# Mixing parts of a tile summed in PSUM with channels on partitions, two heads' errors sharing 32 columns

## What was changed

The three parts of a tile are summed in PSUM, in `obank`, with channels on partitions: the carried matmuls swap their operands and open the sum, `y` is added to it by two matmuls against the identity (`attended`), and the heads' products are added behind that (`apply`). Channels of two neighbouring heads share one block of 32 partitions of `obank`. So the errors of two heads lie in one strip of 96 columns: 16 of the first head, 32 of zeros, 16 of the second at column 48, and zeros again; each head's stationary operand is a window of 32 columns of it, with the other head's half zero. ScalarE copies the finished sum once into `ysumt`, and the projection follows in the same tile. The transposes back and of the sum, the copy `y2t` and the adds `yi` and `ysum` are gone. `inner` is issued two tiles ahead, behind the update of the state.

```diff
@@ -1416,6 +1416,7 @@
     NT = OWN // P
     OUTS = 4
     GH = P // D
+    EW = MROWS + D
 
     def place(h):
         k, r = divmod(h // 2, MBLOCKS)
@@ -1431,18 +1432,14 @@
         res = sb("mres", [P, NT, C])
         den = [sb(f"den{i}", [P, H]) for i in range(2)]
         y = [sb(f"y{i}", [P, H, D]) for i in range(2)]
-        e = [sb(f"e{i}", [P, H, PAD]) for i in range(2)]
+        e = [sb(f"e{i}", [P, H // 2, 2 * EW]) for i in range(2)]
         am = [sb(f"am{i}", [P, NQ, QH, P]) for i in range(2)]
         snew = [sb(f"snew{i}", [P, C]) for i in range(2)]
-        y2t = [sb(f"y2t{i}", [P, NQ * P]) for i in range(2)]
-        yi = [sb(f"yi{i}", [P, H, D]) for i in range(2)]
-        ysum = [sb(f"ysum{i}", [P, H, D]) for i in range(2)]
         ysumt = [sb(f"ysumt{i}", [P, CB, P]) for i in range(2)]
         outt = [sb(f"outt{i}", [P, C]) for i in range(OUTS)]
         abank = [ctx.enter_context(nc.psum_tensor(f"abank{i}", [P, QH, P], FP32)) for i in range(NQ)]
         ybank = ctx.enter_context(nc.psum_tensor("ybank", [P, CH], FP32))
-        zbank = ctx.enter_context(nc.psum_tensor("zbank", [P, CH], FP32))
-        obank = ctx.enter_context(nc.psum_tensor("obank", [P, NQ, P], FP32))
+        obank = ctx.enter_context(nc.psum_tensor("obank", [P, CB, CH], FP32))
         kbank = ctx.enter_context(nc.psum_tensor("kbank", [P, CH], FP32))
 
         e_cleared = sem("e_cleared")
@@ -1454,15 +1451,10 @@
         a_done = steps["m_a"]
         am_done = steps["m_am"]
         i_done = steps["m_i"]
-        yi_done = steps["m_yi"]
         o_done = steps["m_o"]
-        y2t_done = steps["m_y2t"]
         s_done = steps["m_s"]
         snew_done = steps["m_snew"]
         state_done = steps["m_state"]
-        z_done = steps["m_z"]
-        ysum_done = steps["m_ysum"]
-        w_done = steps["m_w"]
         ysumt_done = steps["m_ysumt"]
         p_done = steps["m_p"]
         out_done = steps["m_out"]
@@ -1483,7 +1475,8 @@
 
 
                 def turn(k):
-                    pe.wait_ge(out_done, START + k - 2)
+                    pe.wait_ge(y_done, START + k)
+                    pe.wait_ge(out_done, START + k - 1)
                     for q in range(NQ):
                         last = nc.tensor.transpose(ybank[:, P * q:P * (q + 1)], mix.yraw[:, q, span(k)], ident[:, :])
                     last.then_inc(yt_done, 1)
@@ -1502,55 +1495,47 @@
 
                 def carried(k):
                     pe.wait_ge(state_done, START + k)
-                    pe.wait_ge(yi_done, START + k)
-                    pe.wait_ge(snew_done, START + k)
+                    pe.wait_ge(ysumt_done, START + k)
                     for g in range(CB):
-                        last = nc.tensor.matmul(kbank[:, P * g:P * (g + 1)], mix.qa[:, g, span(k)],
-                                                state[:, P * g:P * (g + 1)], start=True, stop=True)
+                        last = nc.tensor.matmul(obank[:, g, 0:P], state[:, P * g:P * (g + 1)],
+                                                mix.qa[:, g, span(k)], start=True, stop=False)
                     last.then_inc(i_done, 1)
 
 
+                def attended(k):
+                    pe.wait_ge(y_done, START + k + 1)
+                    for g in range(CB):
+                        nc.tensor.matmul(obank[:, g, 0:P],
+                                         y[k % 2][:, GH * g:GH * (g + 1), :].rearrange("p h d -> p (h d)"),
+                                         ident[:, :], start=False, stop=False)
+
+
                 def apply(k):
-                    pe.wait_ge(y2t_done, START + k)
                     pe.wait_ge(e_done, START + k + 1)
                     pe.wait_ge(am_done, START + k * NQ + NQ)
                     for h in range(H):
-                        q, j = divmod(h, QH)
                         a, i = place(h)
-                        last = nc.tensor.matmul(obank[PAD * j:PAD * (j + 1), q, :], e[k % 2][:, h, :],
-                                                am[k % 2][:, a, i, :], start=True, stop=True)
+                        rows = slice(MROWS * a, MROWS * (a + 1))
+                        last = nc.tensor.matmul(obank[rows, h // GH, 0:P],
+                                                e[k % 2][:, h // 2, MROWS * (h % 2):MROWS * (h % 2 + 1)],
+                                                am[k % 2][:, a, i, :], start=False, stop=(h % 2 == 1))
                     last.then_inc(o_done, 1)
 
-                def turn_back(k):
-                    pe.wait_ge(y2t_done, START + k + 1)
-                    pe.wait_ge(ysumt_done, START + k)
-                    for q in range(NQ):
-                        last = nc.tensor.transpose(zbank[:, P * q:P * (q + 1)], y2t[k % 2][:, P * q:P * (q + 1)],
-                                                   ident[:, :])
-                    last.then_inc(z_done, 1)
-
 
                 def update(k):
-                    pe.wait_ge(yi_done, START + k + 1)
+                    pe.wait_ge(snew_done, START + k)
+                    errors = e[k % 2][:, :, :].rearrange("p a (b x) -> p a b x", x=EW)
                     for g in range(CB):
-                        last = nc.tensor.matmul(kbank[:, C + P * g:C + P * (g + 1)],
-                                                mix.ka[:, k, P * g:P * (g + 1)],
-                                                e[k % 2][:, GH * g:GH * (g + 1), 0:D], start=True, stop=True)
+                        last = nc.tensor.matmul(kbank[:, C + P * g:C + P * (g + 1)], mix.ka[:, k, P * g:P * (g + 1)],
+                                                errors[:, GH // 2 * g:GH // 2 * (g + 1), :, 0:D],
+                                                start=True, stop=True)
                     last.then_inc(s_done, 1)
 
-                def turn_sum(k):
-                    pe.wait_ge(ysum_done, START + k + 1)
-                    for g in range(CB):
-                        last = nc.tensor.transpose(
-                            zbank[:, P * g:P * (g + 1)],
-                            ysum[k % 2][:, GH * g:GH * (g + 1), :].rearrange("p h d -> p (h d)"), ident[:, :])
-                    last.then_inc(w_done, 1)
-
-
-                def project(k, ahead):
+
+                def project(k):
                     pe.wait_ge(w_loaded, 16)
                     pe.wait_ge(ysumt_done, START + k + 1)
-                    pe.wait_ge(y_done, START + k + 1 + ahead)
+                    pe.wait_ge(y_done, START + min(k + 2, NT))
                     pe.wait_ge(out_done, START + k)
                     for g in range(CB):
                         last = nc.tensor.matmul(ybank[:, 0:C], ysumt[k % 2][:, g, :], w_proj[:, g, :],
@@ -1559,22 +1544,17 @@
 
                 turn(0)
                 inner(0)
+                inner(1)
                 for k in range(NT):
-                    if k + 1 < NT:
-                        inner(k + 1)
                     carried(k)
+                    attended(k)
                     apply(k)
                     if k + 1 < NT:
                         turn(k + 1)
-                    if k:
-                        turn_sum(k - 1)
-                    if k + 1 < NT:
                         update(k)
-                    turn_back(k)
-                    if k:
-                        project(k - 1, 1 + (k + 1 < NT))
-                turn_sum(NT - 1)
-                project(NT - 1, 0)
+                    if k + 2 < NT:
+                        inner(k + 2)
+                    project(k)
 
             @block.gpsimd
             def _(pool):
@@ -1586,7 +1566,9 @@
                     pool.wait_ge(mix.vnext_loaded, 16)
                     pool.wait_ge(y_done, START + k + 1)
                     pool.wait_ge(s_done, START + k - 1)
-                    nc.gpsimd.tensor_tensor(e[k % 2][:, :, 0:D], y[k % 2][:, :, :],
+                    pool.wait_ge(o_done, START + k - 1)
+                    nc.gpsimd.tensor_tensor(e[k % 2][:, :, :].rearrange("p a (b x) -> p (a b) x", x=EW)[:, :, 0:D],
+                                            y[k % 2][:, :, :],
                                             mix.vnext[:, k, :].rearrange("p (h d) -> p h d", d=D),
                                             ALU.subtract).then_inc(e_done, 1)
 
@@ -1603,30 +1585,21 @@
 
             @block.scalar
             def _(act):
-                def back(k):
+                def both(k):
                     act.wait_ge(o_done, START + k + 1)
-                    act.wait_ge(z_done, START + k - 1)
-                    nc.scalar.activation(y2t[k % 2][:, :], obank[:, :, :].rearrange("p q t -> p (q t)"),
-                                         ACT.Copy).then_inc(y2t_done, 1)
-
-                def both(k):
-                    act.wait_ge(w_done, START + k + 1)
                     act.wait_ge(p_done, START + k - 1)
-                    nc.scalar.activation(ysumt[k % 2][:, :, :].rearrange("p g t -> p (g t)"), zbank[:, 0:C],
-                                         ACT.Copy).then_inc(ysumt_done, 1)
```

(51 more changed lines are left out.)

## What the kernel has to compute

```python
y = jnp.einsum('bhts,bhsd->bhtd', attn, v)
e = v[:, :, 1:, :] - y[:, :, :-1, :]
...
qa = -jax.nn.leaky_relu(-q2 * scale, negative_slope=LEAKY_SLOPE)
ka = jax.nn.sigmoid(MA_K * (k2 * scale))
w = jnp.einsum('bhtd,bhsd->bhts', qa, ka)
w = jnp.tril(w)
y2 = jnp.einsum('bhts,bhsd->bhtd', w, e)
...
return merge(y) @ W_proj + merge(y2) @ W_proj
```

## Baseline

| | |
|---|---|
| time, median of 3 runs | 570.07 us (569.53 to 570.76) |
| the profiled execution's own time | 569.67 us |
| its span on the slowest core | 568.0 us (cores 563.3 to 568.0) |
| TensorE busy (matmul) | 499.3 us, 88% |
| VectorE busy | 453.5 us, 80% |
| ScalarE busy | 331.3 us, 58% |
| GpSimd busy | 50.6 us, 9% |

### Profiler output for the unedited kernel

One profiled execution on the slowest core, in us unless ns is written; L12 is line 12 of the kernel. 1 busy time (PEld: TensorE's weight loads), 2 busy tenths in 40 slices (PEclk: granted clock), 3 DMA queues, 4 the chain that ended last, 5 costly groups with the idle time before them and its releaser, 6 DMA issues. The chain is left out here.

```text
span 568.0 us, 11075 instructions; the slowest of 8 cores (563.3 to 568.0 us)
## 1 busy us (share of the span) xinstructions
PE 499.3 (88%) x4124; PEld 199.3 (35%) x4124; DVE 453.5 (80%) x1194; ACT 331.3 (58%) x420; POOL 50.6 (9%) x106
## 2 busy tenths in 40 slices
PE   0969997897899999999999999999998998787995
PEld 0545765232323222322222222222223223326774
DVE  3387274986899999999999999999999982517773
ACT  1165533564457676686777677687787878580111
POOL 1720000200010100030000000000000001202220
PEclk9979999577889999999999999999999999998999
DMA  7228841062003400001513000000000003402001
GB/s 202 94 87 209 187 149 37 1 94 59 20 20 58 76 20 20 2 18 32 82 48 104 2 1 1 2 1 3 2 1 2 1 0 96 148 2 76 10 21 48
DMA packets 29160, 28.91 MB, mean 51 GB/s; under 512 B 3505, under 2 KB 28338, under 8 KB 29106
## 3 DMA queue, kind: packets, MB, share of 16 engines
q1 hardware_dynamic: 26626, 24.26, 18.0%
q10 hardware_dynamic: 1840, 1.84, 1.1%
q0 software_dynamic: 640, 2.10, 1.0%
HBM read 16.52 MB, written 11.54 MB: 49 GB/s over the span
## 5 line engine op out<-in xcount | busy, mean ns | idle before, releaser
L1317 ACT ACTIVATE prob<-score 128x1024 f32<-128x1024 f32 (+3 forms) x320 | 271.7, 897 | 124.3 <-PE score L1188 69.2
L1342 DVE TENSOR_REDUCE pmax<-slot 128x1 f32<-128x512 f32 x384 | 239.4, 682 | 7.7 <-PE slot L1153 7.4
L1153 PE MATMUL slot<-kst,qst 64*128 64x512 f16 (+3 forms) x640 | 188.7, 368 | 25.3 <-DVE pmax L1337 7.2
L1181 PE MATMUL score<-qst,kst 64*128 64x512 f16 (+3 forms) x640 | 151.5, 356 | 2.5 <-ACT prob L1317 2.1
L1204 PE MATMUL acc<-prob,val 128*17 128x512 f32 (+3 forms) x1280 | 151.9, 547 | 0.2 <-ACT yraw L1298 0.2
L1153 PEld LDWEIGHTS slot<-kst,qst 64*128 64x128 f16 x640 | 50.4, 95 | 207.3 <-DVE pmax L1342 126.0
L1337 DVE CUSTOM_DVE_ANT_0 sums<-slot,mask_qk 128x256 bf16<-128x256 f32 (+3 forms) x256 | 111.0, 485 | 5.3 <-PE slot L1153 2.8
L1181 PEld LDWEIGHTS score<-qst,kst 64*128 64x128 f16 x640 | 38.2, 95 | 22.9 <-ACT prob L1317 11.5
L1188 PE MATMUL score<-mask_kq,pick 64*128 64x64 f16 x512 | 44.5, 196 | 0.0
L1188 PEld LDWEIGHTS score<-mask_kq,pick 64*128 64x128 f16 x512 | 34.8, 99 | 11.4 <-issue 1.6
L1204 PEld LDWEIGHTS acc<-prob,val 128*17 128x17 f32 x1280 | 21.6, 96 | 36.5 <-issue 31.7
(11 more groups left out here) (158 smaller groups left out, 367.3 us busy)
## 6 DMA issues: line engine op xcount, KB each, us to landing
kst<-k_scratch SPq DMA_DIRECT2D x24, 128.0 KB, 4.4
qst<-q_scratch SPq DMA_DIRECT2D x24, 128.0 KB, 6.3
x_all<-x_in SPq DMA_DIRECT2D x4, 512.0 KB, 10.6
xn_scratch<-xn SPq DMA_DIRECT2D x4, 512.0 KB, 6.3
q_scratch<-part SPq DMA_DIRECT2D x8, 256.0 KB, 3.9
k_scratch<-part SPq DMA_DIRECT2D x8, 256.0 KB, 3.2
y_scratch<-yt POOLq DMA_DIRECT2D x8, 256.0 KB, 2.3
earlier_yraw<-y_scratch SPq DMA_DIRECT2D x4, 512.0 KB, 4.3
```

The costliest lines, as they stand in the source:

```text
L1153: last = nc.tensor.matmul(slot[w % SLOTS][:, at:at + wd], qst[c % BUFS][rows_of(h), column(n, h), P * i:P * (i + 1)], kst[seg][rows_of(h), ...
L1181: last = nc.tensor.matmul(score[half][:, e, 0:wd], keys, qst[c % BUFS][rows_of(h), column(n, h), t0:CH], start=True, stop=not diag)
L1317: nc.scalar.activation(prob[(2 * b + half) % (2 * PROBS)][:, :, 0:wd], score[half][:, :, 0:wd], ACT.Exp, scale=by).then_inc(exp_done, 1)
L1342: last = nc.vector.tensor_reduce(dst, src, AX.X, ALU.max)
```

## On the chip

Run time went down by 1.4%.

The changed kernel takes 563.26 us (median of 4 executions, 561.92 to 565.59) beside 570.41 us before; the ratio is 0.9864, with a 95% interval of 0.9831 to 0.9896. That is 7.2 us less by the medians, between 5.9 and 9.6 us less by the interval. The forecast of 566.3 us had the side right, but the time lies under its range, 564.5 to 572.0 us. The profiled execution took 562.38 us.

The account below looks back on a forecast made before the run. TensorE was taken to bound the last stage; 0.47 us a tile over seven tiles (3.3 us) plus 1.1 us at the end made 4.4 us, cut to 3.8 for handoffs: 570.07 to 566.3 us, range 564.5 to 572.0 us.

Parts of the forecast that it names:

- that TensorE bounds the kernel: Last stage: the chain of waits runs over TensorE's matmuls almost without a gap, one tile taking 5.99 us.
- the other engines' work beside it is worth nothing: Two adds on VectorE and one copy on ScalarE, taken away by the change, gain nothing by themselves.
- 0.47 us a tile: Net TensorE saving per tile, 0.97 us removed against 0.50 us added; over seven tiles 3.3 us.
- the sum ends at the last add: End of the kernel: last tile's path from carried matmuls to last add, 6.2 us; nothing counted behind it.
- That VectorE's work stays shorter than the new period: Steady tiles: VectorE's work for a tile fits the shortened period, so no new wait is expected.
- The removed transposes and issue: TensorE, per tile: transposes back 0.63 us, those of the sum 0.22 us, issue 0.12 us, together 0.97 us.
- The own part: TensorE, per tile: two added 128x128 products against the identity, 0.45 us by the rows, taken as 0.50 us.
- the forecast of 1.1 us: Last tile: one copy, two sets of transposes and one add leave its path; the projection before only moves; 1.1 us saved.
- The 0.6 us set aside for new handoffs: Whole sum: 3.8 us taken off instead of 4.4 us, to allow for new handoffs.
- The strongest rival: Apply matmuls: two heads in a row on one 32-column block double apply, 0.8 us more a tile, about 572 us; slower 0.32.

## Afterwards

### Why the prediction had the side right and the gain too small

**The main cause.** The kernel gained 7.2 us, 5.9 to 9.6 by the interval: by the traces 4.0 us in the six tiles between the first and the last, 2.3 us in the last tile and 1.1 us behind the last add. The largest piece comes from the four of the six tiles that ran at the full period before; such a steady tile fell from 5.99 to 5.15 us because two things came together: 0.48 us less of TensorE work, net of the own part, and the projection moved behind the inner products. With only the projection moved, the kernel before went to 5.62 us a tile. With everything else of the change and the projection at its early place, a tile stayed at 5.99 us. Both together give 5.15. So the removed transposes won nothing in a steady tile until the order was changed as well; the move alone was worth 0.37 us a tile, and behind it the 0.48 us counted almost in full.

**The step that failed: that TensorE bounds the kernel, its chain almost without a gap, and that the other engines' work beside it is worth nothing.** The chain of waits was full of TensorE because TensorE's own work was nearly as long, 5.62 us, as the loop that really set 5.99 us: inner products, masks on VectorE, add, masks, attention, projection, next inner products. The timeline before shows this loop without slack, and the kernel before with the projection moved out of it shows what it cost. The signs were there: 0.13 us of issue ahead of the projection, and a projection of 1.10 us that took 0.86 us where it had not waited. The forecast read both as TensorE's own time. It listed the removed instructions and passed over the change of order in the same diff, so it counted 0.47 us a tile where 0.84 went in each of the four steady tiles.

**A second step that failed: the sum ends at the last add and puts what follows it at nothing.** From the last add to the end of the span the kernel before took 3.3 us in the mean of eight cores, the changed kernel 2.2 us. Before, seven of eight cores loaded instructions behind their last store; after, none did. This stretch is 1.1 us of the gain, nearly as much as the 1.2 us by which the six tiles were mis-sized. It was neither forecast nor aimed at, and why the transfer falls there is not shown.

**That VectorE's work stays shorter than the new period and makes no new wait: right, but only with the new order.** Two adds of the removed size, with one operand in PSUM as the removed ones had, left the period at 5.15 us when they were put back on VectorE in the changed kernel. With the projection set back to its early place, TensorE waited 0.6 us for VectorE in every tile.

**The terms of the sum.** The removed transposes and issue, 0.97 us a steady tile, went as counted. The own part, taken as 0.50 us, costs 0.45; leaving it out took the period from 5.15 to 4.70 us. The six tiles between the first and the last gave 4.0 us, where 0.47 us each would have been 2.8. The last tile gave 2.3 us, 6.60 to 4.32; the forecast of 1.1 us and the 0.87 us of a projection that moves into the first tile make 2.0, nearly right. The first tile, for which the forecast also counted 0.47 us, took 0.1 us more in the mean of eight cores, with that projection in it. So the first and the last tile together gave 0.6 us more than forecast. The 0.6 us set aside for new handoffs were not needed. Beside the 1.2 us of the six tiles and the 1.1 us behind the last add, these make up, but for rounding, the 3.4 us by which the forecast was short.

**The strongest rival, that neighbouring heads on one block of 32 columns would double apply: it did not happen.** Apply takes 1.05 us where it took 1.01, with four records in a row on one block instead of two. So the 0.8 us a tile that widened the range upwards did not come, while the range downwards left out the wait that the new order removes and the 1.1 us behind the last add.

**What stays open.** In the changed kernel GpSimd's state add ends about 0.05 us before the weights of the next carried matmuls load. Where two adds with both operands in SBUF, put back on VectorE, lengthened this add by 0.18 us, the period grew by 0.18 us. TensorE and the loop over VectorE and GpSimd are thus about equally long now, and no run separates them. With the projection early in the changed kernel, taking VectorE's add out of the loop lowered a tile only from 5.99 to 5.94 us, and the wait for `y` stayed at 0.56 us. There the early place costs by itself; how much of the 5.99 us before is due to the place alone and how much to VectorE's masks and add was not separated. The cost of the first tile's clock varies from core to core by more than its mean changed, so its share of the whole gain is not settled. The pieces of the gain come from one profiled execution of each kernel; whether the kernel before loads instructions behind its last store in its other executions too is not known.

### What to carry to other kernels

A chain that is nearly all one engine does not show that the engine sets the pace: look for the few tenths of issue in it and for an instruction group that is longer there than elsewhere, and follow what it waited for on the other engine round the loop. Where two loops are about equally long, shortening one wins nothing; the order that takes a wait out of the longer one has to come with it. When a diff removes instructions and also reorders, count the two apart. And follow the span to its end: what lies behind the last result is part of the time as well.

### What the runs showed of the hardware that was not expected

- Products of 128 rows by 32 columns ran almost as densely with two heads in a row on the same 32 columns (1.05 us for 16 heads) as with neighbours on different ones (1.01 us).
- A core that loaded instructions behind its last store took 3.1 to 3.7 us from its last add to its end, one that did not 2.2 to 2.4 us. That held on all 24 cores of three profiled kernels: the one before, the changed one, and the one before with only the projection moved.
- The matmuls right behind `inner`, which uses 32 rows of the array each, cost 0.2 us more: carried took 0.64 us behind `inner` and 0.45 us behind the projection, and the projection 1.06 us behind `inner` and 0.86 us behind transposes. The Trainium skill, page TensorEngine Tiling (Array Packing), Key Properties, says that a change of the tiling mode drains TensorE; these rows agree, though no run separates the drain from other costs.
- GpSimd's add took 0.91 us instead of 0.73 us beside VectorE adds with both operands in SBUF, and the first of these took 0.90 instead of 0.41 us; with one operand in PSUM neither slowed. The Trainium skill, page SBUF — State Buffer, Who interferes with whom, says that a VectorE instruction with two SBUF inputs contends with a GpSimd instruction that reads SBUF, and that one with at most one SBUF input, outside the two-port modes, does not; these runs agree.
- TensorE's granted clock fell to the lower level, 1.2 of 2.4 GHz, in the first tile on some cores and not on others: on seven of eight before, on four of eight after. Ahead of it TensorE had waited 2.6 us for the masks, on the core without the fall before too. The stretches of core 1 before show it (us, TensorE busy and records, granted clock, DMA share, GB/s):

```profile
513.00:515.60 2.60, 0.03 (x4) 1.00 0.96 334
515.60:517.80 2.20, 2.20 (x40) 0.78 0.09 25
517.80:519.70 1.90, 1.90 (x33) 0.50 0.00 0
```

From the first inner products to the second tile's carried matmuls, a core without the fall took 10.1 us before and 10.15 us after (with one projection more), and one with it 11.1 us before and 11.7 to 12.9 after. This is a spread of one us and more between cores, and no run ties it to a line of the diff: over the eight profiled kernels the first tile is long by such an amount on three to seven of eight cores.
